# Graph attention on eight cores: odd units three slots behind the even ones, table steps of GpSimd ahead of a root

## The chip, the cores and the metric

The kernel runs on all 8 cores of one Trainium2 chip. Each core computes 1024 of the 8192 rows of the output and exchanges nothing with the others. The time is the device time of the slowest core in microseconds (us), as the median of several runs. One execution was also taken with the profiler; its page and trace are those of the slowest core, core 1.

## The reference

One graph attention layer over a dense adjacency, with a normed input and a residual:

```python
h = jnp.maximum(_layernorm(x, axis=-1), 0.0)
x = x + gat(h, adj, W, We, be, a_src, a_dst, Wr, br)

def gat(x, adj, W, We, be, a_src, a_dst, Wr, br):   # 8 heads of 32, n = 8192
    h = (x @ W.T).reshape(n, 8, 32)
    attn = s_src[:, None, :] + s_dst[None, :, :]     # from h with a_src, a_dst
    attn = attn + adj[:, :, None] * We[:, 0] + be
    attn = jnp.where((adj > 0)[:, :, None], attn, -jnp.inf)
    attn = softmax(leaky_relu(attn, 0.2), axis=1)
    return einsum('ijh,jhd->ihd', attn, h).reshape(n, 256) + x @ Wr.T + br
```

x is 8192 x 256, adj is 8192 x 8192, all in fp32. The large part is the score of every pair of nodes for each of 8 heads: on each core 8 x 1024 x 8192 scores, their exponentials and their products with h.

## The kernel before, in words

**The front (about 0 to 125 us).** A loop over t, the 64 tiles of 128 nodes of x. VectorE takes the statistics of a tile (`stat`, `aggregate`), GpSimd turns them into a scale and an offset for eight tiles at once (`root`, line 635 on: two short operations, a power of `halves`, two more), ScalarE norms the tile with them (`normal`, L776), TensorE transposes it (`flip_x`, L1287), ScalarE copies it back (`flipped`, L783), TensorE projects it (`project`, L1317; for the first eight tiles also the residual, L1325), and VectorE keeps the results (`rest`, L985 and L989, and `weigh`, L1011). For the first eight tiles `rest` adds `xb`, which GpSimd prepares (`with_residual`, L633), one tile two loop steps ahead. ScalarE's order is fixed too: while it waits for a root, the copies behind it wait. After four tiles are weighed SP stores them (`store_table`, L467). The last part of the front finds one `shift` for each head, with a few short steps between VectorE and TensorE, and then the exponentials begin. Meanwhile GpSimd also makes the adjacency tables of units 0, 1 and 2, in steps that the dict `TABLE_STEPS` places at a t of its loop.

**The middle part.** The adjacency of a core is cut into 44 units: four blocks of 256 output rows, each with 11 units of 6 tiles (units 0, 12, 23 and 34 have 4). For each unit GpSimd makes a table of two arrays, `tables(u, step)`: step 0 three operations on `pen` (L613, L615, L617), step 1 the array `up` (L621), steps 2 and 3 one sum each (L624, L627). The tables lie in a ring of three, so step 1 of unit u waits for the last score of unit u - 3 (`e_ready`). For each unit u and head m, in this order: TensorE adds the row terms into the bank `V[u % 2]` (`row`, six matmuls, L1370), VectorE makes the score from the bank and the table (`score`, L1045), ScalarE takes the exponential (`exp`, L836), and TensorE multiplies it with the table of h in `chunk`s (L1421 numerator, L1418 denominator). The first score of a unit waits for `tables_ready` of that unit. After a unit's last score the bank is filled for unit u + 2 from `raw`, four tiles by ScalarE (`inject`, L804) and two by VectorE (`inject_last`, L1133).

**What sets the order.** Units of even and odd number run interleaved. The function `slot(u, m)` gives each score a slot: an even unit takes every second slot from 16 (u // 2), an odd one every second slot from 16 (u // 2) + `STEP`. TensorE, VectorE and ScalarE all go through `ORDER`, which is sorted by slot; every engine is a queue in this order. `CHUNK_AT` says how many slots after a unit's first score its chunks begin, for even and for odd units; `chunks_until(slot)` issues those that are due behind each row. SP's loads are sorted by slots as well (`due`): `load_raw`, `load_pair`, `load_sel`. At the end of a block ScalarE copies the sums out (`keep`), TensorE turns them, VectorE divides and GpSimd adds the residual (`finish`, L715 on), after it has made the table of that unit.

At the junction between the two parts few matmuls are due. There `keep_warm(n)` (L1343) issues matmuls of zeros behind rows of unit 1, until the chunks begin.

Of the kernel before, what the change touches and what calls it, by code (L numbers as in the profile page):

```python
# [12 lines left out]
P = 128  # L13
# [7 lines left out]
T = N // P  # L21
# [32 lines left out]
XPARTS = [(0, 2), (2, 4)] + [(t, t + 4) for t in range(4, T, 4)]  # L54
XFIRST = 9
ROOTS = [(0, 2), (2, 4), (4, 8)] + [(t, t + 8) for t in range(8, T, 8)]
TABLE_STEPS = {7: (0, 0), 9: (0, 1), 10: (0, 2), 12: (0, 3), 14: (1, 0), 17: (1, 1), 20: (1, 2), 23: (1, 3),
               28: (2, 0), 33: (2, 1), 39: (2, 2), 47: (2, 3)}
SEL_AT = 1
LATE = 48  # L60
EARLY_ROWS = {LATE + 3 + 2 * m: m for m in range(H - 1)}
WARM = 4
STEP = 5
CHUNK_AT = (11, 10)


def slot(u, m):

    return 16 * (u // 2) + 2 * m + STEP * (u % 2)

# [5 lines left out]
def size_of(u):  # L76
    return SIZES[u // UB][u % UB]


def first_tile(u):  # L80
    return sum(SIZES[u // UB][:u % UB])
# [14 lines left out]
def chunk_order():  # L96

    found = []
    for u in range(NU):
        for part in range(2):  # L100
            start = slot(u, 0) + 8 * part + CHUNK_AT[u % 2]
            n, per = 0, size_of(u) // 2
# [14 lines left out]
def last_chunks(n):  # L117

    w = (n + 1) * UB - 1
    return slot(w, 0) + CHUNK_AT[w % 2]  # L120

# [15 lines left out]
def gat_layer(nc, x, adj_t, W, We, be, a_src, a_dst, br, W_t, Wr_t, out):  # L137
    ctx = ExitStack()
    with ctx:
# [38 lines left out]
        zeros = sb("zeros", [P, 512], BF16)  # L178
# [99 lines left out]
        flip = [V[1][:, 2 * IB:4 * IB], V[1][:, 4 * IB:]]  # L278
# [140 lines left out]
        def _(sp):  # L419
# [14 lines left out]
            def load_raw(u):  # L434
                ib, first, size = u // UB, first_tile(u), size_of(u)
                if u >= 2:
                    sp.wait_ge(tables_ready, u - 1)
                    sp.wait_ge(injected, u - 1)
                    if u >= 4:
                        sp.wait_ge(last_injected, u - 3)  # L440
                sp.dma_start(raw[:, u % 2, 0:size], adj_t[first * P:(first + size) * P, ib * IB:(ib + 1) * IB]
                             .rearrange("(n p) i -> p n i", p=P)).then_inc(adj_here[u % 2], 16)
# [36 lines left out]
                    sp.dma_start(row_dram.rearrange("t h j -> (t h) j"), q_full[:, 0:P]).then_inc(quarter_stored, 16)  # L479

            load_raw(0)
            for n in range(5, XFIRST):
                load_x(n)
            for b in range(NB):
                if b == OT // BT:
                    store_rs()
                if b:
                    store_table(b - 1)
                    if XFIRST + b - 1 < len(XPARTS):
                        load_x(XFIRST + b - 1)  # L490
                if b == 1:
                    load_raw(1)
                if b == 4:
                    sp.wait_ge(rs_stored, 16)
                    first = first_tile(2) * P
                    sp.dma_start(third_adj.rearrange("p (n i) -> p n i", i=IB),
                                 adj_t[first:first + size_of(2) * P, 0:IB].rearrange("(n p) i -> p n i", p=P))\
                      .then_inc(third_here, 16)
                for g in range(2):
                    if b == (g + 1) * QT // BT + 3:  # L500
                        store_quarter(g)
                first = b - QT // BT - 3
                if first == 0:
                    sp.wait_ge(quarter_stored, 64)
                    sp.wait_ge(drow_ones, 1)
                    for k in range(HS_RING):
                        sp.wait_ge(hs_stored[k], 16)
                if 0 <= first < 3:

                    for j in range(STRIPS):  # L510
                        sp.dma_start(drow[j * HALF + first * H:j * HALF + (first + 1) * H, :, :]
                                     .rearrange("h b (q j) -> h (b q) j", j=P),
                                     split_dram[first, 0:OT].rearrange("q h j -> h q j")).then_inc(drow_here, 16)
                elif 3 <= first < 3 + SEL_RING:
                    sp.wait_ge(sel_ready, 2 * (first - 2))
                    load_sel(first - 3)
                    for n in range(PAIR_RING - 4):
                        if min(PAIRS[n][0], SEL_RING - 1) == first - 3:
                            load_pair(n)
                if b == 14:  # L520
                    load_raw(2)
# [16 lines left out]
            def store_result(n):  # L538
# [7 lines left out]
            due += [(slot(u - SEL_RING, H - 1) + 1, load_sel, u) for u in range(SEL_RING, NU)]  # L546
            due += [(slot(PAIRS[n - PAIR_RING][0], 8) + CHUNK_AT[PAIRS[n - PAIR_RING][0] % 2] - 4, load_pair, n)
                    for n in range(PAIR_RING, len(PAIRS))]
# [40 lines left out]
        def _(gp):  # L589
# [11 lines left out]
            def tables(u, step):  # L601
                size = size_of(u) * IB
                here = third_adj if u == 2 else raw[:, u % 2].rearrange("p t i -> p (t i)")[:, 0:size]
                pens = pen[:, 0:size]
                down, up = tbl[:, u % TBL_RING, 0, 0:size], tbl[:, u % TBL_RING, 1, 0:size]
                if step == 0:
                    if u == 2:
                        gp.wait_ge(third_here, 16)
                    else:
                        gp.wait_ge(adj_here[u % 2], 16 * (u // 2 + 1))  # L610
                    if u:
                        gp.wait_ge(tables_ready, u)
                    gp.tensor_scalar(pens, here, NEAR, 0.0, ALU.min, ALU.max).then_inc(pen_step, 1)  # L613
                    gp.wait_ge(pen_step, 5 * u + 1)
                    gp.tensor_scalar(pens, pens, BIG, 1.0 / NEAR, ALU.mult, ALU.mult).then_inc(pen_step, 1)  # L615
                    gp.wait_ge(pen_step, 5 * u + 2)
                    gp.tensor_scalar(pens, pens, -BIG, 1.0, ALU.add, ALU.mult).then_inc(pen_step, 1)  # L617
                elif step == 1:
                    if u >= TBL_RING:
                        gp.wait_ge(e_ready, OP[(u - TBL_RING, H - 1)] + 1)  # L620
                    gp.tensor_scalar(up, here, -(1.0 + KAPPA), 0.0, ALU.mult, ALU.add).then_inc(pen_step, 1)  # L621
                elif step == 2:
                    gp.wait_ge(pen_step, 5 * u + 3)
                    gp.tensor_tensor(down, pens, here, ALU.add).then_inc(pen_step, 1)  # L624
                else:
                    gp.wait_ge(pen_step, 5 * u + 5)
                    gp.tensor_tensor(up, up, pens, ALU.add).then_inc(tables_ready, 1)  # L627
# [64 lines left out]
            for t in range(T):  # L692
                for g, (lo, hi) in enumerate(ROOTS):
                    if g >= 3 and hi <= stats_until(t) and (t == 0 or hi > stats_until(t - 1)):
                        root(g)
                if 2 <= t + 2 < OT:
                    with_residual(t + 2)
                for g in range(NQ - 1):
                    if t == (g + 1) * QT:
                        quarter(g)  # L700
                    if g < 2 and t == (g + 1) * QT + 9:
                        split(g)
                if t in TABLE_STEPS:
                    tables(*TABLE_STEPS[t])
            quarter(NQ - 1)
            split(NQ - 2)
            split(NQ - 1)
# [572 lines left out]
        def _(pe):  # L1280
            mm = nc.tensor.matmul
# [58 lines left out]
            def keep_warm(n):  # L1340

                for _ in range(n):
                    mm(num_bank[:, :], zeros[:, 0:P], zeros[:, :], start=False, stop=False, skip_group_check=True)  # L1343
# [32 lines left out]
            for t in range(T):  # L1376
# [11 lines left out]
                if t in EARLY_ROWS:  # L1388
                    row(0, EARLY_ROWS[t])

            pe.wait_ge(weighted, T)
            clear([V[1][:, j * 2 * IB:(j + 1) * 2 * IB] for j in range(STRIPS)]).then_inc(v_clear, 1)
            clear([num_bank[:, :]])
# [6 lines left out]
               start=True, stop=True).then_inc(range_back, 1)  # L1400
# [44 lines left out]
            for u, m in ORDER:  # L1445
                if u == 0:
                    continue
                row(u, m)
                if (u, m) == (1, 0):
                    pe.wait_ge(smax_spread, 1)  # L1450
                    turn_quarter(NQ - 2)
                    turn_quarter(NQ - 1)
                if (u, m) == (1, 3):
                    pe.wait_ge(quarter_kept, NQ)
                    clear([late_bank]).then_inc(late_clear, 1)
                if slot(u, m) < CHUNK_AT[0]:
                    keep_warm(WARM)
                chunks_until(slot(u, m))
                if slot(u, m) in TURNS:
                    turn_sums(*TURNS[slot(u, m)])  # L1460
                if slot(u, m) in WIPES:
                    n = WIPES[slot(u, m)]
                    pe.wait_ge(turn_read, 2 * n + 2)
                    clear([turned[n % 2]]).then_inc(turn_wiped, 1)
# [68 lines left out]
```

## Time and profile before

| | |
|---|---|
| median of 3 runs | 763.3 us (763.28 to 763.54) |
| profiled execution | 764.0 us, span of its slowest core 761.9 us |
| spans of the 8 cores | 758.1 to 761.9 us |
| busy: TensorE, VectorE, ScalarE, GpSimd | 94%, 90%, 84%, 79% of the span |
| mean granted clock of TensorE | 0.973 to 0.981 |
| score L1045 | 355 instructions, mean 1.686 us, busy 575.9 us |
| exp L836 | 352 instructions, mean 1.534 us, busy 533.3 us |
| chain that ended last | VectorE's score L1045 59% of the span |

The shares of busy time are means over stages with different limits. TensorE's busy time comes from a model of overlapping matmuls, so 94% does not mean that it works at its peak. The stretches of the windows view, and the waits in the timeline, say which engine was last in which stage. A timeline row tells when an instruction (or a run of equal ones) began, how long it took and, in brackets, how long the engine was idle ahead of it and who released it.

### The profile page before, as it was taken

The numbers are of one execution on the slowest core, as the hardware profiler recorded it, in microseconds if no ns is written. First come the engines' busy times: TensorE is split into PE (matmuls) and PEld (weight loads), VectorE is DVE, ScalarE is ACT, GpSimd is POOL, SyncE is SP. The second block draws the span as 40 slices with busy tenths as digits, with TensorE's granted clock in tenths as the row PEclk, the third lists the DMA queues.
The fourth block names the chain that finished last, engine by engine and source line by source line (L and its number), as shares of the span: only waits on it lengthen the run. The fifth ranks groups of instructions, "written<-read, shape, count | busy, mean of one in ns | idle before, by whom it ended". The sixth has DMA issues, their size and how long they took to land.

```text
span 761.9 us, 24419 instructions; the slowest of 8 cores (758.1 to 761.9 us)
## 1 busy us (share of the span) xinstructions
PE 718.5 (94%) x10739; PEld 324.0 (43%) x10739; DVE 685.6 (90%) x752; ACT 643.7 (84%) x586; POOL 604.1 (79%) x388
## 2 busy tenths in 40 slices
PE   7898797999999999899999999999999999999994
PEld 4676662343444344334444343343444433443442
DVE  4887477899999998999999989999999899999971
ACT  2465565999999998999999989999999989999970
POOL 5399732989889869899989779999987989998400
PEclk9999896999999999999999999999999999999997
DMA  6797665344344244254344344434424435434100
GB/s 176 196 273 201 170 182 152 81 117 133 98 128 135 86 124 125 86 165 126 101 129 118 98 121 118 127 120 131 119 87 130 124 95 145 130 90 130 46 17 19
DMA packets 103691, 94.27 MB, mean 124 GB/s; under 512 B 16024, under 2 KB 102808, under 8 KB 103576
## 3 DMA queue, kind: packets, MB, share of 16 engines
q1 hardware_dynamic: 102216, 91.83, 42.5%
q8 instruction: 87, 1.43, 0.8%
q10 hardware_dynamic: 1360, 0.79, 0.3%
q14 instruction: 28, 0.23, 0.1%
HBM read 81.03 MB, written 11.57 MB: 122 GB/s over the span
## 4 chain that ended last, share of the span: by engine, by line
DVE 65%; PE 16%; issue 7%; POOL 6%; ACT 3%; DMA 2%; DVEq 0%; ACTq 0%; POOLq 0%
DVE ps L1045 59%; PE den_bank L1418 4%; PE num_bank L1421 4%; DVE v L1133 3%; PE v L1370 2%; PE v L1317 2%; ACT ps L836 2%; DMA ps<-in_L_gnn_W_t_dram 1%; POOL ps L640 1%; DMA ps<-in_x_dram 1%; PE num_bank L1317 1%; PE v L1287 1%; POOL tbl L624 1%; POOL tbl L627 1%; POOL pen L615 1%
## 5 line engine op out<-in xcount | busy, mean ns | idle before, releaser
L1045 DVE SCALAR_TENSOR_TENSOR ps<-v,tbl 128x1536 f32<-128x1536 f32 (+1 forms) x355 | 575.9, 1686 | 13.2 <-PE v L1370 12.4
L836 ACT ACTIVATE ps<-ps,shift 128x1536 f32<-128x1536 f32 (+1 forms) x352 | 533.3, 1534 | 32.8 <-DVE ps L1045 12.0
L1421 PE MATMUL num_bank<-ps,table 128*32 128x256 f32 x4096 | 258.1, 384 | 0.0
L1418 PE MATMUL den_bank<-ps,table 128*1 128x256 f32 x4096 | 252.5, 378 | 0.0
L1421 PEld LDWEIGHTS num_bank<-ps,table 128*32 128x32 f32 x4096 | 115.8, 109 | 95.6 <-issue 37.2
L1370 PE MATMUL v<-drow,sel 27*128 27x256 bf16 x2048 | 140.6, 275 | 14.3 <-ACT v L804 10.0
L627 POOL TENSOR_TENSOR tbl<-tbl,pen 128x1536 f32<-128x1536 f32 (+1 forms) x44 | 149.4, 3396 | 3.3
L624 POOL TENSOR_TENSOR tbl<-pen,raw 128x1536 f32<-128x1536 f32 (+1 forms) x43 | 146.0, 3395 | 3.4
L1418 PEld LDWEIGHTS den_bank<-ps,table 128*1 128x1 f32 x4096 | 88.6, 83 | 112.6 <-issue 36.1
L1370 PEld LDWEIGHTS v<-drow,sel 27*128 27x128 bf16 x2048 | 41.0, 92 | 165.5 <-issue 100.2
L621 POOL TENSOR_SCALAR tbl<-raw 128x1536 f32<-128x1536 f32 (+1 forms) x43 | 62.1, 1443 | 34.4 <-DVE ps L1045 32.1
L613 POOL TENSOR_SCALAR pen<-raw 128x1536 f32<-128x1536 f32 (+1 forms) x43 | 61.4, 1428 | 7.2 <-POOL tbl L627 5.8
L615 POOL TENSOR_SCALAR pen<-pen 128x1536 f32<-128x1536 f32 (+1 forms) x44 | 63.5, 1442 | 3.6
L617 POOL TENSOR_SCALAR pen<-pen 128x1536 f32<-128x1536 f32 (+1 forms) x44 | 63.2, 1437 | 3.6
L1317 PE MATMUL v<-ps 128*128 128x280 f32 x184 | 53.4, 415 | 3.9 <-DVE stage L1011 3.1
L804 ACT ACTIVATE v<-raw 128x1024 f32<-128x1024 f32 (+2 forms) x44 | 44.3, 1006 | 10.2 <-DVE ps L1045 4.6
L783 ACT ACTIVATE ps<-v 128x256 f32<-128x256 f32 x64 | 24.4, 381 | 32.6 <-PE v L1287 32.3
L776 ACT ACTIVATE ps<-ps 128x256 f32<-128x256 f32 x64 | 37.8, 591 | 13.8 <-POOL ps L644 13.8
L1317 PEld LDWEIGHTS v<-ps 128*128 128x128 f32 x184 | 32.8, 198 | 10.3 <-issue 5.4
L1287 PE MATMUL v<-eye,ps 128*128 128x128 f32 x128 | 26.5, 291 | 8.5 <-ACT ps L776 7.3
L1133 DVE TENSOR_SCALAR v<-raw 128x512 f32<-128x512 f32 x42 | 29.2, 695 | 4.4
L715 POOL TENSOR_SCALAR inlo<-rsum 128x16 f32<-128x16 f32 x4 | 1.0, 255 | 38.8 <-DVE rsum L1149 38.6
(150 smaller groups left out, 282.4 us busy)
## 6 DMA issues: line engine op xcount, KB each, us to landing
table<-table_dram SPq DMA_DIRECT2D x128, 264.0 KB, 4.0
raw<-in_adj_dram SPq DMA_DIRECT2D x40, 768.0 KB, 5.7
ps<-in_x_dram SPq DMA_DIRECT2D x15, 512.0 KB, 9.0
table_dram<-stage SPq DMA_DIRECT2D x8, 528.0 KB, 5.0
table_dram<-table SPq DMA_DIRECT2D x8, 528.0 KB, 4.7
sel<-col_dram SPq DMA_DIRECT2D x256, 6.0 KB
raw<-in_adj_dram SPq DMA_DIRECT2D x4, 512.0 KB, 5.0
resid_dram<-ps SPq DMA_DIRECT2D x1, 1024.0 KB, 13.1
```

Source lines behind the costliest of these rows:

```text
L613: gp.tensor_scalar(pens, here, NEAR, 0.0, ALU.min, ALU.max).then_inc(pen_step, 1)
L615: gp.tensor_scalar(pens, pens, BIG, 1.0 / NEAR, ALU.mult, ALU.mult).then_inc(pen_step, 1)
L617: gp.tensor_scalar(pens, pens, -BIG, 1.0, ALU.add, ALU.mult).then_inc(pen_step, 1)
L621: gp.tensor_scalar(up, here, -(1.0 + KAPPA), 0.0, ALU.mult, ALU.add).then_inc(pen_step, 1)
L624: gp.tensor_tensor(down, pens, here, ALU.add).then_inc(pen_step, 1)
L627: gp.tensor_tensor(up, up, pens, ALU.add).then_inc(tables_ready, 1)
L836: nc.scalar.activation(here, here, ACT.Exp, bias=shift[:, m:m + 1], scale=scales[m]).then_inc(p_ready, 1)
L1045: ins = v.scalar_tensor_tensor(ps[:, u % 2, m, lo:hi], V[u % 2][:, lo:hi], 0.0, tbl[:, u % TBL_RING, bass.ds(which[m], 1), lo:hi].rearrang ...
L1317: ins = mm(proj_bank(t)[:, 0:C + LG], hnT[:, t % 4, c, :], wall[:, c, 0:C + LG], start=(c == 0), stop=(c == CK - 1))
L1370: ins = mm(V[u % 2][:, a * IB:(a + 1) * IB], sel[rows, s, r, m, :], drow[rows, ib, :], start=False, stop=False, skip_group_check=True)
L1418: ins = mm(DEN[part][g * D:g * D + 1, :], table[:, s, j, C + m:C + m + 1], p, start=False, stop=False, skip_group_check=True)
L1421: ins = mm(NUM[part][g * D:(g + 1) * D, :], table[:, s, j, m * D:(m + 1) * D], p, start=False, stop=False, skip_group_check=True)
```

## The change

Five things are changed. `STEP` goes from 5 to 3: odd units begin three slots behind the even ones. `CHUNK_AT` of odd units goes from 10 to 12. The steps of the first three tables stand at other loop steps of the front, some ahead of a root that they stood behind. `load_raw(1)` stands right behind `load_raw(0)` in SP's queue. At the junction five matmuls of zeros are added before a wait, and `keep_warm` issues 8 instead of 4.

```diff
-TABLE_STEPS = {7: (0, 0), 9: (0, 1), 10: (0, 2), 12: (0, 3), 14: (1, 0), 17: (1, 1), 20: (1, 2), 23: (1, 3),
...
+TABLE_STEPS = {3: [(0, 0), (0, 1)], 4: [(0, 2)], 5: [(0, 3)], 6: [(1, 0)], 9: [(1, 1)], 11: [(1, 2)], 13: [(1, 3)],
...
-STEP = 5
-CHUNK_AT = (11, 10)
+STEP = 3
+CHUNK_AT = (11, 12)
...
             load_raw(0)
+            load_raw(1)
             for n in range(5, XFIRST):
                 load_x(n)
...
-                if b == 1:
-                    load_raw(1)
...
-                if t in TABLE_STEPS:
-                    tables(*TABLE_STEPS[t])
+                for u, step in TABLE_STEPS.get(t, []):
+                    tables(u, step)
...
+            for _ in range(5):
+                mm(flip[(T - 1) % 2], zeros[:, 0:P], zeros[:, :], start=False, stop=False, skip_group_check=True)
             pe.wait_ge(weighted, T)
...
                 if slot(u, m) < CHUNK_AT[0]:
-                    keep_warm(WARM)
+                    keep_warm(2 * WARM)
```

VectorE's queue in the middle part, from the `inject_last` behind the last score of an even unit (into `v0`) on; `v0` and `v1` are the banks of even and odd units. Before:

```order
L1133 TENSOR_SCALAR v0<-raw 128x512
L1045 SCALAR_TENSOR_TENSOR ps<-v1,tbl 128x1536
L1045 SCALAR_TENSOR_TENSOR ps<-v0,tbl 128x1536
L1045 SCALAR_TENSOR_TENSOR ps<-v1,tbl 128x1536
L1045 SCALAR_TENSOR_TENSOR ps<-v0,tbl 128x1536
L1045 SCALAR_TENSOR_TENSOR ps<-v1,tbl 128x1536
L1133 TENSOR_SCALAR v1<-raw 128x512
L1045 SCALAR_TENSOR_TENSOR ps<-v0,tbl 128x1536
L1045 SCALAR_TENSOR_TENSOR ps<-v1,tbl 128x1536
```

The same place in the changed kernel, whose lines in this part have numbers lower by one:

```order
L1132 TENSOR_SCALAR v0<-raw 128x512
L1044 SCALAR_TENSOR_TENSOR ps<-v1,tbl 128x1536
L1044 SCALAR_TENSOR_TENSOR ps<-v0,tbl 128x1536
L1044 SCALAR_TENSOR_TENSOR ps<-v1,tbl 128x1536
L1132 TENSOR_SCALAR v1<-raw 128x512
L1044 SCALAR_TENSOR_TENSOR ps<-v0,tbl 128x1536
L1044 SCALAR_TENSOR_TENSOR ps<-v1,tbl 128x1536
```

The last row of each piece is the first score of the next odd unit, the one that waits for its table. Between the first row and it stand seven rows before, six of them scores, and five now, four of them scores.

GpSimd's queue in the front, from the end of the root of tiles 8 to 15 on (L644 and L643 are the last operation of a root, L633 and L632 the residual add of one tile, L613 and L612 the first operation of a table's step 0). Before:

```order
L644 TENSOR_SCALAR ps<-ps 128x8
L633 TENSOR_TENSOR ps<-ps 128x256 x3
L638 TENSOR_SCALAR ps<-ps 128x8
L640 TENSOR_TENSOR ps<-ps,halves 128x8
L642 TENSOR_TENSOR ps<-ps 128x8
L644 TENSOR_SCALAR ps<-ps 128x8
L613 TENSOR_SCALAR pen<-raw 128x1024
L615 TENSOR_SCALAR pen<-pen 128x1024
L617 TENSOR_SCALAR pen<-pen 128x1024
L621 TENSOR_SCALAR tbl<-raw 128x1024
```

And now:

```order
L643 TENSOR_SCALAR ps<-ps 128x8
L632 TENSOR_TENSOR ps<-ps 128x256
L612 TENSOR_SCALAR pen<-raw 128x1024
L614 TENSOR_SCALAR pen<-pen 128x1024
L616 TENSOR_SCALAR pen<-pen 128x1024
L620 TENSOR_SCALAR tbl<-raw 128x1024
L632 TENSOR_TENSOR ps<-ps 128x256
L623 TENSOR_TENSOR tbl<-pen,raw 128x1024
L632 TENSOR_TENSOR ps<-ps 128x256
L626 TENSOR_TENSOR tbl<-tbl,pen 128x1024
L612 TENSOR_SCALAR pen<-raw 128x1536
```

The whole table of unit 0 and step 0 of unit 1 now stand ahead of the root of tiles 16 to 23, and the residual adds of tiles 6 and 7 stand between the table's steps.

TensorE's queue at the junction (L1370 and L1369 are a row, L1347 and L1346 clear banks, L1343 and L1342 are `keep_warm`, L1397 and L1398 the first matmul towards `shift`). Before:

```order
L1370 MATMUL v<-drow,sel 128x256 x4
L1347 MATMUL v<-zeros 128x512 x3
L1347 MATMUL num_bank<-zeros 128x512
L1370 MATMUL v<-drow,sel 128x256 x4
L1343 MATMUL num_bank<-zeros 128x512 x2
L1397 MATMUL v<-eye,ends 32x128
```

And now:

```order
L1369 MATMUL v<-drow,sel 128x256 x4
L1391 MATMUL v<-zeros 128x512 x5
L1346 MATMUL v<-zeros 128x512 x3
L1346 MATMUL num_bank<-zeros 128x512
L1369 MATMUL v<-drow,sel 128x256 x4
L1342 MATMUL num_bank<-zeros 128x512 x2
L1398 MATMUL v<-eye,ends 32x128
```

The five added matmuls stand ahead of the clearing of the banks, which waits until the last tile is weighed.

## Rows read from the trace of the kernel before

**Rows 1.** The page's first line.

```profile
span 761.9 us, 24419 instructions; the slowest of 8 cores (758.1 to 761.9 us)
```

**Rows 2.** Windows, core 1: busy us (instructions) by engine, PEclk, DMA share, GB/s.

```profile
80.00:90.00 10.00, 9.33 (x35) 6.99 (x35) 4.69 (x20) 5.15 (x16) 9.23 (x14) 0.74 0.55 146
...
120.00:130.00 10.00, 6.98 (x30) 2.25 (x31) 7.08 (x23) 6.46 (x7) 0.00 (x0) 0.50 0.72 212
...
150.00:200.00 50.00, 48.96 (x842) 19.87 (x840) 49.68 (x33) 47.53 (x32) 44.75 (x22) 1.00 0.40 113
```

**Rows 3.** Timeline of VectorE: start us, us, engine line op.

```profile
196.03 0.69 DVE L1133 TENSOR_SCALAR v<-raw 128x512 f32<-128x512 f32 x1
196.63 8.40 DVE L1045 SCALAR_TENSOR_TENSOR ps<-v,tbl 128x1536 f32<-128x1536 f32 x5
205.15 0.69 DVE L1133 TENSOR_SCALAR v<-raw 128x512 f32<-128x512 f32 x1
...
224.24 0.69 DVE L1133 TENSOR_SCALAR v<-raw 128x512 f32<-128x512 f32 x1
```

**Rows 4.** Timeline of GpSimd, same period: steps 1 to 3 of an odd unit.

```profile
196.01 1.47 POOL L621 TENSOR_SCALAR tbl<-raw 128x1536 f32<-128x1536 f32 x1 [1.37 <-DVE ps L1045]
197.56 3.51 POOL L624 TENSOR_TENSOR tbl<-pen,raw 128x1536 f32<-128x1536 f32 x1
201.15 3.50 POOL L627 TENSOR_TENSOR tbl<-tbl,pen 128x1536 f32<-128x1536 f32 x1
```

**Rows 5.** Timeline of TensorE, same period: the first and the fifth row behind T.

```profile
197.39 0.39 PE L1370 MATMUL v<-drow,sel 27*128 27x256 bf16 x6
...
204.37 0.39 PE L1370 MATMUL v<-drow,sel 27*128 27x256 bf16 x6
```

**Rows 6.** Timelines of VectorE and GpSimd behind a `finish`.

```profile
478.58 0.69 DVE L1133 TENSOR_SCALAR v<-raw 128x512 f32<-128x512 f32 x1
...
480.49 1.48 POOL L621 TENSOR_SCALAR tbl<-raw 128x1536 f32<-128x1536 f32 x1
```

**Rows 7.** Timeline of GpSimd in the front.

```profile
27.82 2.09 POOL L633 TENSOR_TENSOR ps<-ps 128x256 f32<-128x256 f32 x3
34.91 0.55 POOL L638 TENSOR_SCALAR ps<-ps 128x8 f32<-128x8 f32 x1 [4.99 <-DVE ps L921]
...
37.84 1.04 POOL L613 TENSOR_SCALAR pen<-raw 128x1024 f32<-128x1024 f32 x1
...
42.99 2.36 POOL L624 TENSOR_TENSOR tbl<-pen,raw 128x1024 f32<-128x1024 f32 x1
...
47.86 0.20 POOL L638 TENSOR_SCALAR ps<-ps 128x8 f32<-128x8 f32 x1
...
50.60 1.47 POOL L613 TENSOR_SCALAR pen<-raw 128x1536 f32<-128x1536 f32 x1 [0.24 <-issue]
```

**Rows 8.** Timeline of SP: the issue of the third adjacency load.

```profile
49.17 1.03 SPq L496 DMA_DIRECT2D ps<-in_adj_dram  x1
```

**Rows 9.** DMA view: issues, KB each, median us to landing.

```profile
ps<-in_adj_dram SPq DMA_DIRECT2D x1, 768.0 KB, 10.5
```

**Rows 10.** Timeline of ScalarE in the front: two waits for a root.

```profile
65.38 0.60 ACT L776 ACTIVATE ps<-ps 128x256 f32<-128x256 f32 x1 [2.50 <-POOL ps L644]
...
78.81 0.60 ACT L776 ACTIVATE ps<-ps 128x256 f32<-128x256 f32 x1 [4.84 <-POOL ps L644]
```

**Rows 11.** Timeline of VectorE in the front: casts of `sel`.

```profile
34.73 0.66 DVE L1026 CAST sel<-step_pick 128x1024 bf16<-128x1024 f32 x1
...
38.14 1.28 DVE L1026 CAST sel<-step_pick 128x1024 bf16<-128x1024 f32 x1
```

**Rows 12.** Timelines of TensorE and ScalarE at the junction.

```profile
118.36 0.82 PE L1347 MATMUL v<-zeros 128*128 128x512 bf16 x3 [2.36 <-DVE table L1011]
...
123.18 1.91 PE L1343 MATMUL num_bank<-zeros 128*128 128x512 bf16 x4
...
124.20 7.39 ACT L836 ACTIVATE ps<-ps,shift 128x1024 f32<-128x1024 f32 x7 [3.54 <-DVE shift L1120]
```

More of the change, by code:

```diff
@@ L56 @@
 ROOTS = [(0, 2), (2, 4), (4, 8)] + [(t, t + 8) for t in range(8, T, 8)]
-TABLE_STEPS = {7: (0, 0), 9: (0, 1), 10: (0, 2), 12: (0, 3), 14: (1, 0), 17: (1, 1), 20: (1, 2), 23: (1, 3),
-               28: (2, 0), 33: (2, 1), 39: (2, 2), 47: (2, 3)}
+TABLE_STEPS = {3: [(0, 0), (0, 1)], 4: [(0, 2)], 5: [(0, 3)], 6: [(1, 0)], 9: [(1, 1)], 11: [(1, 2)], 13: [(1, 3)],
+               18: [(2, 0)], 25: [(2, 1)], 31: [(2, 2)], 40: [(2, 3)]}
 SEL_AT = 1
```

## The prediction, made before the changed kernel ran

> **What bounds the kernel now.** I read the page's top first: the profiled execution took 764.0 us, its span 761.9 [rows 1], and the three runs shown have a median of 763.3. All times below are sums against 764.0; the forecast is then lowered by the 0.7 between the two. Next the busy time by stage [rows 2]: from 150 to 200 us VectorE is busy 49.68 of 50 us, so the long middle part (about 150 to 725 us) is VectorE's, while in the stretches before 130 us no engine is full and the granted clock of TensorE drops to 0.74 and 0.50. Then one period of the middle part, the time in which one even and one odd unit are finished, on VectorE [rows 3]: an even unit's last score ends at 196.03 (I call this T), `inject_last` takes 0.60 to the next score, five scores and their drain take 8.52, the odd unit's `inject_last` stands at 205.15, and the next T is 224.24. That is 28.21 us with no idle time; a score has a pitch of (224.24 - 205.15 - 0.60) / 11 = 1.68. Whatever makes VectorE wait here lengthens the kernel one for one. Last the other engines of the same period. GpSimd waited 1.37 us for T and then ran steps 1 to 3 of the odd unit's table from 196.01 to 201.15 + 3.50 = 204.65, that is 8.64 us [rows 4]. TensorE's rows have a pitch of (204.37 - 197.39) / 4 = 1.745, 27.9 of the 28.2 us [rows 5]: nearly full, and in front of VectorE by about one row.
>
> **The odd units two slots earlier.** This term decides. `tables(u, 1)` waits for the last score of unit u - 3, because the ring has three tables; for an odd u that is an even unit, so the wait ends at T. The first score of u waits for `tables(u, 3)`. Between T and that first score VectorE has, before: 0.60 + 8.52 + 0.60 + 1.68 = 11.40 us of work against GpSimd's 8.64, a margin of 2.76 that nobody sees [rows 3, 4]. In the changed order three scores, not five, stand between the two `inject_last`, and one after them: 0.60 + 3 x 1.68 + 0.12 (drain) + 0.60 + 1.68 = 8.04 us. The table comes 0.60 later than that, and with the hand-over between two engines I count 0.65. No work on VectorE can fill it, since its queue is in order: behind the waiting score stand all scores and `inject_last` of both units, and ScalarE's `exp` and TensorE's chunks wait for those. TensorE does not hide it: it takes the new even row 1.36 us after T [rows 5], the odd unit's row stands three rows on, so it ends near T + 1.36 + 3 x 1.745 + 0.39 = T + 7.0, before VectorE gets there.
>
> How many: odd units 5 to 43 are 20. Unit 23 has four tiles, its steps are two thirds as long (5.8 us): no wait. Units 13, 25 and 35 follow the short units 12, 23 and 34, whose scores pass VectorE faster; there TensorE's pitch sets the pace and the wait of up to 1.7 is partly made up again: 0.5 each, 1.5 together. The other 16 make 16 x 0.65 = 10.4. After each of three blocks GpSimd also runs `finish`, and then comes late to step 1, before by 1.91 us at 478.58 [rows 6]; 2.76 covered that, now it adds to the wait, less what the waits ahead give back: 0.6 each, 1.8. Sum of the middle part: **+13.7 us**. Its ends: 7 where TensorE's lateness hides half of it, 18 where the hand-over is slow and lateness piles up.
>
> The other effects of the slot numbers cost nothing here. The odd chunks keep their slot (5 + 10 = 3 + 12 = 15), so the chunks' order against even units stays, and odd `exp` has two more slots before its chunk. The load of the next odd `raw`, on SP, now waits for the table of the unit before it (T + 8.6) and not only for `inject`; behind it stand loads for later chunks, which their own waits hold longer, and GpSimd wants the data only after all six steps of the even unit. The two `inject`s now stand three slots apart: ScalarE is 47.53 of 50 us busy [rows 2], so what the second one delays is made up in the eleven slots behind it. One row that stood alone at the end now stands alone at the start; the end is bound by TensorE's remaining chunks either way: 0, at most 1.
>
> **GpSimd's table steps in the front.** Steps of unit 0 move from behind the root of tiles 16 to 23 to between the residual adds of tiles 5, 6 and 7. Before, those three adds ran in one go from 27.82 to 29.9 [rows 7]. Now the add of tile 5 ends at 28.5; steps 0 and 1 take 42.99 - 37.84 = 5.15, so the add of tile 6 ends at 34.4; step 2 (2.4) comes before that of tile 7, ending at 37.5. VectorE's `rest` of both tiles waits for them: 4 to 5 us late. Then step 3 (2.4; both together 47.86 - 42.99 = 4.87) and unit 1's step 0 (three operations like that of 1.47, 4.7 with the gaps between): the root of tiles 16 to 23 begins at 44.6, not 34.91, and ends near 47.3 (a root takes 50.60 - 47.86 = 2.7); unit 1's other steps (8.6) and the next root end near 58.6, where before that root was done at 50.6. Unit 2's step 0 waits for the third adjacency load. It was issued at 49.17, behind the fourth table store, and took 10.5 to land [rows 8, 9]; that store is now 5 us late, so it lands near 64.5, step 0 ends at 69, the next root at 72. Before, ScalarE got this root at 65.38 [rows 10]: 6 us behind at that point. But the wait of 4.84 for the root after it, until 78.81, goes, since GpSimd is then free, and with it the slow clock that followed: 0.74 from 80 to 90 [rows 2] is 5.2 us at 1.2 GHz, about 3 us of loss. 6 - 4.8 - 3 = -2. I take **0**, because TensorE now stands idle near 32 to 35 us and may lose its clock there. Ends: -8 (the late steps cost nothing, both waits that ScalarE had and the slow stretch go) and +8 (6 late, and the clock falls again). The earlier load of `raw` for unit 1 stands ahead of four loads of x on SP; it lies inside these ends.
>
> Steps of the tables now run beside more of VectorE's casts of `sel` and statistics: one cast took 0.66 with no table step beside it and 1.28 with one [rows 11]. The Trainium skill, GPSIMD Engine Reference, section Specifications, says that GpSimd's SBUF interfaces are shared with VectorE and that they collide with VectorE instructions in a two-port mode or with two SBUF inputs. The trace agrees, with 1.28 against 0.66; by that rule the front would lose up to four times 0.6, 2.4 us, and by the sum above nothing.
>
> **The clock at the junction.** TensorE waited 2.36 us before 118.36 [rows 12], and from 120 to 130 the clock was 0.50. The five added matmuls fill about 1.1 us of that wait. If the clock holds, the steps up to `shift` get shorter (the row and the two `keep_warm` matmuls at 1.2 GHz take 0.2 and 0.6 too long, two small matmuls 0.2 each), so the `exp`s that begin at 124.20 and run without a break begin about 1.0 earlier; the chunks of unit 1 wait for these, so 1.0 is the gain and shorter waits of single scores behind them count for nothing. If it doesn't hold, eight matmuls at 1.91 / 4 = 0.48 (four took 1.91) make 3.8 us and hold back the next row. **-1.0**, ends -2.5 and +4.
>
> **Sum.** 764.0 + 13.7 + 0 - 1.0 = 776.7, less 0.7: **776.0 us**.
>
> **Rivals.**
> *The wait is hidden (faster).* TensorE is 27.9 of 28.2 us full. If the odd unit's row comes later than T + 8.2, VectorE waits for the row anyway and the table is no longer last: the middle part costs 0, and -2 and -1 of the other terms are left: 763.3 - 3 = 760. It decides once the row is 1.2 us later than the 7.0 worked out. For it: TensorE's small margin. Against: its row ran a full score ahead of VectorE throughout [rows 3, 5].
> *The front repays much.* Late adds hidden, all waits for roots gone: 776 - 8 = 768. For it: those waits are in the trace; against: the adds sit on VectorE's path.
> *The front or the clock costs.* +8 in the front, or eight slow matmuls at four rows: 780 to 784. For it: the third load, and the new idle time of TensorE near 33 us.
> *The change does less than it says:* GpSimd's steps are ready by another route. The ring of three tables excludes it; about 763.
>
> **How the numbers follow.** Forecast 0.74 (770 to 781), hidden wait 0.06, large gain in front 0.08, costly front or clock 0.10, nothing 0.02. The range 767 to 783 leaves out the first rival, the last, and the tails of the two fronts. A measurement of this kernel tells 0.2% (1.5 us) from no change. Faster 0.07 (the hidden wait and a rest of the front's gain), same 0.04, slower 0.89.
>
> **What would show it.** In the middle part VectorE's first score of each odd unit idles about 0.65 us, released by GpSimd's last table step, some 16 times, more after the three `finish`; the period is 28.9 instead of 28.2 and GpSimd's wait at step 1 grows from 1.4 to 2. In the front GpSimd's adds of tiles 6 and 7 end near 34 and 37, and ScalarE's wait of 4.84 is gone. From 120 to 130 us the clock is near 1. The forecast is wrong if the period stays at 28.2, or if the front differs by more than 8 us.

## The result, and the profile after

The changed kernel takes 777.7 us (median of 3 runs, 777.41 to 778.62) against 763.3 before: 1.018 times the time, 95% interval 1.017 to 1.020, slower by 14.4 us. The forecast was 776.0 and slower. The profiled execution has a span of 776.6 us on its slowest core, core 7, where before it was 761.9 on core 1 [rows 1]. Some executions run with a lower clock on one die and take up to 25 us longer; times, ratios and tables below leave them out. First the page after: its first line, the chain of waits that ended last, and VectorE's score (busy us and mean ns, then the idle time ahead of it and what ended most of it).

```profile
span 776.6 us, 24469 instructions; the slowest of 8 cores (769.9 to 776.6 us)
...
DVE 43%; POOL 31%; PE 15%; issue 5%; DMA 3%; ACT 1%; DVEq 0%; ACTq 0%; SPq 0%; POOLq 0%
DVE ps L1044 39%; POOL tbl L623 10%; POOL tbl L626 10%; POOL tbl L620 4%; PE den_bank L1419 4%; PE num_bank L1422 3%; PE v L1316 3%; PE v L1369 2%; POOL pen L616 2%; POOL pen L614 1%; POOL pen L612 1%; DMA ps<-in_adj_dram 1%; DMA ps<-in_L_g
...
L1044 DVE SCALAR_TENSOR_TENSOR ps<-v,tbl 128x1536 f32<-128x1536 f32 (+2 forms) x355 | 577.2, 1685 | 23.7 <-POOL tbl L626 12.2
```

The score is as fast as before, 1685 ns against 1686. What is new is GpSimd in the chain: its three table operations (L620, L623, L626) hold 24% of the span. VectorE's waits for the last table step sum to 12.2 us, and before there were none.

Now one period, VectorE first. It answers to [rows 3].

```profile
199.71 0.69 DVE L1132 TENSOR_SCALAR v<-raw 128x512 f32<-128x512 f32 x1
200.31 5.08 DVE L1044 SCALAR_TENSOR_TENSOR ps<-v,tbl 128x1536 f32<-128x1536 f32 x3
205.50 0.69 DVE L1132 TENSOR_SCALAR v<-raw 128x512 f32<-128x512 f32 x1
206.10 1.75 DVE L1044 SCALAR_TENSOR_TENSOR ps<-v,tbl 128x1536 f32<-128x1536 f32 x1
208.34 20.06 DVE L1044 SCALAR_TENSOR_TENSOR ps<-v,tbl 128x1536 f32<-128x1536 f32 x12 [0.49 <-POOL tbl L626]
228.51 0.69 DVE L1132 TENSOR_SCALAR v<-raw 128x512 f32<-128x512 f32 x1
```

GpSimd in the same period, against [rows 4].

```profile
199.69 1.47 POOL L620 TENSOR_SCALAR tbl<-raw 128x1536 f32<-128x1536 f32 x1 [1.99 <-DVE ps L1044]
201.24 3.50 POOL L623 TENSOR_TENSOR tbl<-pen,raw 128x1536 f32<-128x1536 f32 x1
204.82 3.49 POOL L626 TENSOR_TENSOR tbl<-tbl,pen 128x1536 f32<-128x1536 f32 x1
```

The two fences are one loop. VectorE's score frees the table at 199.7, GpSimd makes the new one until 204.82 + 3.49 = 208.31, and at 208.34 VectorE goes on. The period is 228.51 - 199.71 = 28.80 us where it was 28.21. GpSimd waited 1.99 at step 1 (forecast: 2), not 1.37.

To see where the 14 us are, I divided the profiled execution of each core into parts: up to the first `exp`; from there to the last score of unit 2 ("junction"); to the last score of unit 40 ("middle"); and to TensorE's last matmul ("tail"). Behind that matmul the result is still stored, and the execution ends. Means over the eight cores:

| us | first `exp` (range over cores) | junction | middle | tail | behind it |
|---|---|---|---|---|---|
| before | 123.3 (121.5 to 124.8) | 43.6 | 536.9 | 49.7 | 6.6 |
| after | 122.0 (119.0 to 125.2) | 45.2 | 549.5 | 49.9 | 6.4 |
| difference | -1.3 | +1.6 | +12.6 | +0.2 | -0.2 |
| difference of the slowest cores (7 after, 1 before) | +1.0 | +2.1 | +12.6 | +0.2 | -1.2 |

The mean span of the cores grows by 12.9, that of the slowest core by 14.7. The front is shorter by 1.3 in the mean, but not on the core that is last. GpSimd in the front on core 7 after, against [rows 7]:

```profile
33.21 0.72 POOL L632 TENSOR_TENSOR ps<-ps 128x256 f32<-128x256 f32 x1
...
36.20 0.73 POOL L632 TENSOR_TENSOR ps<-ps 128x256 f32<-128x256 f32 x1
...
44.29 0.52 POOL L637 TENSOR_SCALAR ps<-ps 128x8 f32<-128x8 f32 x1
...
65.10 1.47 POOL L612 TENSOR_SCALAR pen<-ps 128x1536 f32<-128x1536 f32 x1 [3.94 <-DMA ps<-in_adj_dram]
```

ScalarE there, its waits for roots, against [rows 10]:

```profile
47.63 0.60 ACT L775 ACTIVATE ps<-ps 128x256 f32<-128x256 f32 x1 [1.65 <-POOL ps L643]
58.82 0.60 ACT L775 ACTIVATE ps<-ps 128x256 f32<-128x256 f32 x1 [1.80 <-POOL ps L643]
72.31 0.60 ACT L775 ACTIVATE ps<-ps 128x256 f32<-128x256 f32 x1 [3.63 <-POOL ps L643]
```

The residual adds of tiles 6 and 7 end at 33.9 and 36.9 (forecast 34.4 and 37.5), the root of tiles 16 to 23 begins at 44.3 (44.6), and the third adjacency load lets GpSimd go at 65.1 (64.5). The wait of 4.84 before 78.81 is gone. In its place ScalarE waits 3.63 at 72.31 on this core, and the clock falls behind that wait. Windows of core 7 after (columns as in [rows 2]):

```profile
72.00:74.00 2.00, 1.04 (x4) 0.83 (x5) 0.00 (x0) 1.70 (x6) 1.70 (x5) 0.87 0.88 181
74.00:76.00 2.00, 2.00 (x7) 1.39 (x6) 0.71 (x3) 0.81 (x4) 1.85 (x3) 0.50 0.75 172
76.00:78.00 2.00, 2.00 (x9) 1.55 (x8) 1.29 (x6) 1.15 (x5) 1.84 (x3) 0.78 0.73 97
```

TensorE at the junction after, against [rows 12]:

```profile
117.88 1.25 PE L1391 MATMUL v<-zeros 128*128 128x512 bf16 x5
120.30 0.82 PE L1346 MATMUL v<-zeros 128*128 128x512 bf16 x3 [1.17 <-DVE table L1010]
...
123.89 1.89 PE L1342 MATMUL num_bank<-zeros 128*128 128x512 bf16 x8
128.32 0.61 PE L1369 MATMUL v<-drow,sel 27*128 27x256 bf16 x6 [2.54 <-DVE ps L1044]
128.86 3.19 PE L1342 MATMUL num_bank<-zeros 128*128 128x512 bf16 x8
```

ScalarE there, the first exponentials:

```profile
125.19 7.38 ACT L835 ACTIVATE ps<-ps,shift 128x1024 f32<-128x1024 f32 x7 [2.58 <-DVE shift L1119]
```

The zeros held the clock at full speed up to 126 us: eight of them took 1.89 us, where before four took 1.91. ScalarE's wait for the shift fell from 3.54 to 2.58. After the next idle time, 2.54 us before 128.32, the clock fell after all and eight took 3.19. So it went on five cores. On cores 1, 4 and 5 it stayed at full speed behind the same idle time. TensorE on core 1:

```profile
125.72 0.39 PE L1369 MATMUL v<-drow,sel 27*128 27x256 bf16 x6 [2.55 <-DVE ps L1044]
126.05 1.90 PE L1342 MATMUL num_bank<-zeros 128*128 128x512 bf16 x8
```

The next row waits for these eight, and VectorE's next score for that row. VectorE on core 1 and on core 7:

```profile
128.64 1.76 DVE L1044 SCALAR_TENSOR_TENSOR ps<-v,tbl 128x1536 f32<-128x1536 f32 x1 [0.21 <-PE v L1369]
...
132.53 1.76 DVE L1044 SCALAR_TENSOR_TENSOR ps<-v,tbl 128x1536 f32<-128x1536 f32 x1 [1.29 <-PE v L1369]
```

### The profile page after: what moved, and what is told of

It reads as the page before. It is cut to its first block, busy times and chain, and to the rows that moved or that the text cites. A ratio compares the mean times of both kernels' runs of the same rounds, so it can differ in the third digit from the quotient of the medians.

```text
span 776.6 us, 24469 instructions; the slowest of 8 cores (769.9 to 776.6 us)
## 1 busy us (share of the span) xinstructions
PE 719.1 (93%) x10764; PEld 323.7 (42%) x10764; DVE 688.2 (89%) x752; ACT 643.6 (83%) x586; POOL 604.1 (78%) x388
## 4 chain that ended last, share of the span: by engine, by line
DVE 43%; POOL 31%; PE 15%; issue 5%; DMA 3%; ACT 1%; DVEq 0%; ACTq 0%; SPq 0%; POOLq 0%
DVE ps L1044 39%; POOL tbl L623 10%; POOL tbl L626 10%; POOL tbl L620 4%; PE den_bank L1419 4%; PE num_bank L1422 3%; PE v L1316 3%; PE v L1369 2%; POOL pen L616 2%; POOL pen L614 1%; POOL pen L612 1%; DMA ps<-in_adj_dram 1%; DMA ps<-in_L_gnn_W_t_dram 1%; PE v L1286 1%; PE num_bank L1316 1%
## 5 line engine op out<-in xcount | busy, mean ns | idle before, releaser
L1044 DVE SCALAR_TENSOR_TENSOR ps<-v,tbl 128x1536 f32<-128x1536 f32 (+2 forms) x355 | 577.2, 1685 | 23.7 <-POOL tbl L626 12.2
L1369 PE MATMUL v<-drow,sel 27*128 27x256 bf16 x2048 | 139.3, 273 | 26.3 <-ACT v L803 14.9
L626 POOL TENSOR_TENSOR tbl<-tbl,pen 128x1536 f32<-128x1536 f32 (+1 forms) x44 | 149.1, 3388 | 3.3
L623 POOL TENSOR_TENSOR tbl<-pen,raw 128x1536 f32<-128x1536 f32 (+1 forms) x43 | 146.0, 3396 | 3.4
L1369 PEld LDWEIGHTS v<-drow,sel 27*128 27x128 bf16 x2048 | 40.7, 92 | 178.1 <-DVE ps L1044 87.0
L620 POOL TENSOR_SCALAR tbl<-raw 128x1536 f32<-128x1536 f32 (+1 forms) x43 | 61.7, 1435 | 49.4 <-DVE ps L1044 47.4
L612 POOL TENSOR_SCALAR pen<-raw 128x1536 f32<-128x1536 f32 (+1 forms) x43 | 61.7, 1434 | 7.1 <-POOL tbl L626 5.9
L1316 PEld LDWEIGHTS v<-ps 128*128 128x128 f32 x184 | 32.2, 195 | 12.6 <-issue 6.6
```

The source lines that it names most:

```text
L1044: ins = v.scalar_tensor_tensor(ps[:, u % 2, m, lo:hi], V[u % 2][:, lo:hi], 0.0, tbl[:, u % TBL_RING, bass.ds(which[m], 1), lo:hi].rearrang ...
L1316: ins = mm(proj_bank(t)[:, 0:C + LG], hnT[:, t % 4, c, :], wall[:, c, 0:C + LG], start=(c == 0), stop=(c == CK - 1))
L1369: ins = mm(V[u % 2][:, a * IB:(a + 1) * IB], sel[rows, s, r, m, :], drow[rows, ib, :], start=False, stop=False, skip_group_check=True)
```

## Experiments

Each ratio is against runs of the kernel before on the same chip. "Mean of cores" is the mean span of the eight cores over the runs; the time itself is set by the slowest core.

**The slots alone, and all but the slots.** e1 is the changed kernel with the slots put back, e2 the kernel before with the new slots only.

```diff
-STEP = 3            e1, in the changed kernel
-CHUNK_AT = (11, 12)
+STEP = 5
+CHUNK_AT = (11, 10)

-STEP = 5            e2, in the kernel before
-CHUNK_AT = (11, 10)
+STEP = 3
+CHUNK_AT = (11, 12)
```

> The changed kernel with STEP and CHUNK_AT as before (5 and 11, 10); the front's table steps, the early load of raw and the zeros at the junction stay. Theory of the table (the first score of an odd unit waits for GpSimd, which needs 8.64 us from T on, against 8.04 on VectorE): the middle part falls back to 28.21 us a period, 12.6 us less, and the junction has one lone row less, 1 to 2 us; 762 to 764 us. Rival, the front and the junction cost most of the 14.4 us: 770 us or more.

> The kernel before with STEP 3 and CHUNK_AT (11, 12) alone. Theory of the table: 12.6 us in the middle part and 1 to 2 us for one more lone row, 776 to 778 us, with the wait for GpSimd's last table step at the same 17 places. Rival, front and junction: less than 770 us.

e1: 764.1 us, ratio 0.9998 (0.9986 to 1.001). e2: 778.9, ratio 1.0186 (1.0154 to 1.0217). In e1 the junction takes 43.6, the middle 536.9 and the tail 49.7, as before; in e2 45.3, 549.5 and 49.9, as after. VectorE's waits for the last table step in e2 (us in total, times, longest) have the figures of the changed kernel:

```profile
DVE ps L1045 <- POOL tbl L627: 12.2, 17, 1.3
```

So the whole loss belongs to the slots. The other edits together are worth nothing that the time shows.

**Is it the table?** e3 is the changed kernel with step 1 of a table written to an idle buffer ahead of the wait for the ring, so that only steps 2 and 3 (7.1 us) stand behind T. e4 goes the other way: the last operation of step 0 also stands behind that wait, 1.55 us more.

```diff
+    neg = logits.rearrange(...)[:, 0:size] if u >= TBL_RING else up      (e3)
...
     elif step == 1:
+        gp.tensor_scalar(neg, here, ...).then_inc(pen_step, 1)
+    elif step == 2:
         if u >= TBL_RING:
             gp.wait_ge(e_ready, OP[(u - TBL_RING, H - 1)] + 1)
-        gp.tensor_scalar(up, here, ...).then_inc(pen_step, 1)
-    elif step == 2:
...
-        gp.tensor_tensor(up, up, pens, ALU.add)
+        gp.tensor_tensor(up, neg, pens, ALU.add)

-        gp.tensor_scalar(pens, pens, -BIG, 1.0, ...)      (e4)
-    elif step == 1:
         if u >= TBL_RING:
             gp.wait_ge(e_ready, OP[(u - TBL_RING, H - 1)] + 1)
+        gp.tensor_scalar(pens, pens, -BIG, 1.0, ...)
+    elif step == 1:
```

> The changed kernel, in which step 1 of a table (from unit 3 on) goes into a buffer of its own and so runs ahead of the wait for the ring; only steps 2 and 3 stand behind T, 3.51 + 3.50 + 0.08 = 7.1 us. Slots, chunks and injects are as in the changed kernel. Theory of the table: 7.1 is less than 8.04, no wait for the table is left in the middle part, the period is 28.2, and the time 777.7 - 12.6 = 765 us. Rival, the two injects three slots apart or the chunks' new distance hold VectorE back and the table is only last by chance: another wait takes its place, the period stays near 28.8 and the time at 775 us or more.

> The changed kernel with the wait for the ring one operation earlier, ahead of the last operation of step 0: 1.55 us more of GpSimd's work stand behind T, 10.2 us. Theory of the table: each wait grows by 1.55 us, from 0.59 to 2.14 a period; over 18 to 20 odd units 28 to 31 us more, about 806 us; and GpSimd's idle time for T grows. Rival (something else sets the period): 778 us.

e3: 766.7 us, ratio 1.0039 (1.0027 to 1.0051); the waits for tables are all but gone (0.7 us over the middle). e4: 809.0, ratio 1.0582 (1.0538 to 1.0627). One wait in e4, in VectorE's timeline:

```profile
209.16 20.06 DVE L1044 SCALAR_TENSOR_TENSOR ps<-v,tbl 128x1536 f32<-128x1536 f32 x12 [2.14 <-POOL tbl L626]
```

And all of them in its waits (us in total, times, longest):

```profile
DVE ps L1044 <- POOL tbl L626: 42.0, 19, 3.0
```

0.49 became 2.14, that is 1.65 more for 1.55 more behind T, and the middle grew by 28.6. The loop from VectorE to GpSimd and back sets the period of the changed kernel, one for one. But e3 did not come back to 764: its middle takes 539.7, 2.8 more than before, with a period of 28.38 instead of 28.21. TensorE in e3, two rows:

```profile
201.41 0.39 PE L1370 MATMUL v<-drow,sel 27*128 27x256 bf16 x6
203.59 0.39 PE L1370 MATMUL v<-drow,sel 27*128 27x256 bf16 x6 [0.39 <-ACT v L804]
```

The pitch of 1.745 [rows 5] is 2.18 here, because TensorE waits for ScalarE's `inject` of the odd unit. 16 x 1.745 + 0.4 = 28.3: TensorE could be the bound that the table had covered.

**Is that rest TensorE's?** e8 is e3 and e9 is e1, each with the same eight denominator matmuls of every odd unit left out.

```diff
                 p = ps[:, u % 2, m, a * IB:(a + 1) * IB]
+                if is_den and a == 1 and u % 2:
+                    continue
```

> As e3_step1_ahead (STEP 3, no wait for a table), and TensorE is relieved: of every odd unit the eight denominator matmuls of one tile are left out, about 0.8 us of TensorE a period. The disputed point is what makes e3's period 28.38 us when VectorE's own work is 28.21. Theory: TensorE, whose 16 rows at 1.745 and one wait of 0.39 for ScalarE's inject add up to 28.3; with 0.8 less it falls back behind VectorE, the period is 28.21 and the time 764 to 765, about 2.5 under e3's 767.15. Rival: ScalarE or VectorE itself; then the period stays at 28.38 and the time at 766 to 767.

> The control of that: as e1_slots_back (STEP 5), with the same eight denominator matmuls of every odd unit left out. Theory: VectorE bounds the middle part there, so the period stays at 28.21 and the middle part at 536.9; only the tail, which is TensorE's, and the few TensorE-paced units behind short ones get up to 2 us shorter: 762 to 764 against 764.11. Rival: TensorE paces the middle part here too; then 0.8 a period is seen, 745 to 750.

e8: 764.3 us, ratio 1.0003 (0.9993 to 1.0013). e9: 760.8, ratio 0.9959 (0.9945 to 0.9973). VectorE in e8, two ends of even units:

```profile
198.25 0.69 DVE L1133 TENSOR_SCALAR v<-raw 128x512 f32<-128x512 f32 x1
...
226.47 0.69 DVE L1133 TENSOR_SCALAR v<-raw 128x512 f32<-128x512 f32 x1
```

The same in e9:

```profile
196.99 0.69 DVE L1132 TENSOR_SCALAR v<-raw 128x512 f32<-128x512 f32 x1
...
225.20 0.69 DVE L1132 TENSOR_SCALAR v<-raw 128x512 f32<-128x512 f32 x1
```

The regular period fell from 28.38 to 28.22 though TensorE now waits 0.93 for the same `inject`; in e9 it stayed at 28.21. So TensorE, nearly full and with one more wait, is the second bound of the new slots. The control was not quite quiet: its middle got shorter by 2.2, at the ends of blocks and behind short units, where TensorE sets the pace with either slots, and its time fell below the 762 expected. e8 keeps 2.5 us over e9 in the middle, in the mean of the cores 1.3 of it in the two periods around unit 25, 0.9 at units 13 and 35 and 0.5 behind the two other `finish`. What sets the pace there stays open; on three cores one period around unit 25 takes 29.48 against 27.54, with a wait of VectorE for a row of 1.08 us in it.

**The front and the zeros, each alone.** e5 is the kernel before with the new `TABLE_STEPS` and the earlier `load_raw(1)`, e6 the kernel before with the zeros.

```diff
-TABLE_STEPS = {7: (0, 0), 9: (0, 1), ...       (e5)
+TABLE_STEPS = {3: [(0, 0), (0, 1)], 4: [(0, 2)], ...
             load_raw(0)
+            load_raw(1)

+            for _ in range(5):                  (e6)
+                mm(flip[(T - 1) % 2], zeros[:, 0:P], zeros[:, :], ...)
...
-                    keep_warm(WARM)
+                    keep_warm(2 * WARM)
```

> The kernel before with only the new places of GpSimd's table steps in the front and the earlier load_raw(1); STEP, the chunks and the junction as before. Theory: the new places take away the longest wait for a root (4.84 us) but put table steps of 10 us ahead of the root of tiles 16 to 23, and the two about cancel. The mean over the cores of the first exponential, 123.27 us before and 121.2 to 122.0 where all front edits and the junction's were made (of which the junction gave 1.0), should stand near 122.3, and the time at 762.5 to 764. Rival: the front's move is a gain by itself that the junction's eight zeros eat: 760 to 761. Second rival: it is a loss that the junction's zeros repay: 765 to 766.

> The kernel before with only the junction's zeros: five matmuls ahead of the wait, and eight instead of four behind each lone row. Theory: the clock holds up to the shift, the wait of ScalarE for the shift shrinks by 1.0 us (3.54 to about 2.6), the exponentials begin 1.0 earlier in the mean of the cores (122.3) and nothing behind them moves: 762 to 763.3. Rival: eight zeros behind a row that found the clock down hold the next row back and scores wait for it: 765 or more.

e5: 764.1 us, ratio 1.0003 (0.9991 to 1.0014). e6: 762.3, ratio 0.997 (0.996 to 0.9981), by the ratio a gain of 2.3. Mean of cores, and the spread from the fastest core to the slowest, over the runs:

| us | mean of cores | spread | slowest |
|---|---|---|---|
| before | 760.3 | 4.1 | 762.4 |
| e5, front alone | 759.7 | 5.4 | 762.2 |
| e6, zeros alone | 758.6 | 3.2 | 760.2 |
| e1, both | 759.1 | 6.0 | 762.0 |

(e1 ran on another chip; the kernel before has 760.4, 3.9 and 762.3 there.) The new front gains 0.5 in the mean, but the cores lie further apart, so the slowest gains 0.2; with it, the zeros' gain is lost too. In the mean of the cores the two together give 1.3 where one by one they give 0.5 and 1.7. Part of that shows in e5's trace: without any added zeros ScalarE's wait for the shift, 3.46 to 3.76 on all eight cores before, is 2.58 or 2.59 on three. There the zeros have nothing left to gain.

```profile
119.65 7.39 ACT L835 ACTIVATE ps<-ps,shift 128x1024 f32<-128x1024 f32 x7 [2.59 <-DVE shift L1119]
```

The spread has a place. In the changed kernel GpSimd waits for the third adjacency load on every core, 0.56 to 4.08 us, ahead of the root of tiles 32 to 39. Core 7's wait of 3.94 stands above; core 0 has the shortest:

```profile
60.15 1.47 POOL L612 TENSOR_SCALAR pen<-ps 128x1536 f32<-128x1536 f32 x1 [0.56 <-DMA ps<-in_adj_dram]
```

From ScalarE's end of the wait for the root of tiles 8 to 15 to the first `exp`, core 7 takes 97.5 us and core 0 93.0; the cores with waits of 0.6 to 1.2 take 93.0 to 93.2, those with 2.6 take 94.6, those with 4 take 97.5 and 97.7, and only these two lose the clock behind that wait. (The cores come to that root up to 3.7 us apart.) Before, GpSimd reached this load on no core before it had landed.

**A third plan of the front.** e7 is e1 (old slots, with the zeros) with other places for the table steps: residual adds first, roots ahead of steps not yet needed, and the steps of unit 2 behind the roots.

```diff
-TABLE_STEPS = {3: [(0, 0), (0, 1)], 4: [(0, 2)], 5: [(0, 3)], 6: [(1, 0)], 9: [(1, 1)], 11: [(1, 2)], 13: [(1, 3)],
-               18: [(2, 0)], 25: [(2, 1)], 31: [(2, 2)], 40: [(2, 3)]}
+TABLE_STEPS = {5: [(0, 0), (0, 1)], 7: [(0, 2), (0, 3), (1, 0)], 14: [(1, 1), (1, 2)], 22: [(1, 3)],
+               30: [(2, 0)], 31: [(2, 1)], 38: [(2, 2)], 46: [(2, 3)]}
```

> The changed kernel with STEP 5 and the chunks as before, and a third plan of the front: table steps stand in GpSimd's queue so that the residual adds of tiles 6 and 7 go ahead of them and every root goes ahead of the steps that are not yet needed. Theory: the residual adds end near 30 us again (33.9 and 36.9 with the change), the root of tiles 16 to 23 begins near 35 (44.3), the waits of ScalarE for roots of over 2 us go, and the front is 3 to 8 us shorter than in either kernel: 755 to 760. Rival: the front is bound by VectorE and by the loads of x and not by roots; then the first exponential stays near 121 us and the time at 762 to 764.

e7: 757.2 us (756.06 to 757.55), ratio 0.9907 (0.989 to 0.9923): it beats both kernels, by 7.1 and 20. The first `exp` comes at 117.1 in the mean (115.9 to 119.0), and the spread of the spans over the runs is 2.9. GpSimd in its front, on its slowest core:

```profile
29.94 2.09 POOL L632 TENSOR_TENSOR ps<-ps 128x256 f32<-128x256 f32 x3
...
37.48 0.56 POOL L637 TENSOR_SCALAR ps<-ps 128x8 f32<-128x8 f32 x1 [0.62 <-DVE ps L920]
...
72.31 1.47 POOL L612 TENSOR_SCALAR pen<-ps 128x1536 f32<-128x1536 f32 x1
```

Two windows of the same core (columns as in [rows 2]):

```profile
70.00:80.00 10.00, 10.00 (x53) 7.89 (x52) 9.11 (x37) 7.75 (x22) 9.28 (x10) 1.00 0.76 169
80.00:90.00 10.00, 9.32 (x49) 7.35 (x48) 7.52 (x33) 7.09 (x20) 8.21 (x14) 1.00 0.81 245
```

The adds run in one go again, the root of tiles 16 to 23 starts when VectorE's sums are there (0.62), GpSimd comes to the third load without a wait, and the clock is 1.00 where it was 0.74 before [rows 2]. Of ScalarE's waits for roots over 1 us behind 20 us only that for tiles 8 to 15 is left. Roots and the clock did bound the front; it needed the order of steps, not their earliest place.

## Why the forecast came out where it did

**The wait per odd unit.** The mechanism was right and the term a little too large. Forecast 0.65 a period, measured 28.80 - 28.21 = 0.59: the table really comes 0.6 late and the hand-over adds almost nothing (GpSimd's end 208.31, VectorE's start 208.34). On core 7 against core 1 before, twelve regular periods in the middle gave 0.54 to 0.60, together 7.0. The three behind a `finish` gave 1.22, 1.25 and 1.30 against 1.25. Units 13 and 35 gave 0.36 each and the two periods around unit 25 1.09, against 1.5 for the three. That makes the 12.6, under a forecast of 13.7; unit 43's wait falls behind the last score of unit 40 and is hidden in the tail.

**The step that failed: one lone row.** The prediction wrote "One row that stood alone at the end now stands alone at the start; the end is bound by TensorE's remaining chunks either way: 0, at most 1". The junction and the tail cost 1.6 + 0.2 in the mean. From the first `exp` to the last score of unit 2 VectorE now makes 23 scores where it made 22, and behind the last score of unit 40 it makes 18 where it made 19. The tail is TensorE's and returns nothing. At the start the score stands on VectorE's path, and its price hangs on the clock. The 1.6 is a mean of two values: 0.8 on cores 1, 4 and 5, where the clock stayed up, and 2.0 to 2.1 on the other five, where the eight zeros took 2.6 to 3.2 us and the next row came late. All cores of e3, e4 and e8 fall into the same two groups. In e2, without the added zeros, it is 1.9 on six cores of eight, at the low clock. With the old slots (e1, e6) the junction takes 43.6 whatever the clock does. Only one end of the move was priced, and the prediction's own case for the zeros, that slow ones "hold back the next row", came true on five cores.

**A cost that was judged free: the two `inject`s.** The prediction let ScalarE make up their delay "in the eleven slots behind it". e3, e8 and e9 show that TensorE waits for the second one, 0.39 a period, and has no room for it: 0.17 a period. In the changed kernel the table is later still and covers it. Whoever mends the table alone finds it.

**The front and the clock.** Forecast 0 and -1.0; measured up to the first `exp` -1.3 in the mean, but +1.0 on the slowest core. The single times of the front's rows came out within 1 us, and by e5 its sum is 0 in the time. The zeros alone gave -1.2 at the first `exp` in the mean of the cores (122.07 against 123.28) and -2.3 in the time. The part that failed is that the two would add: together they give nothing in the time (e1). One timeline stood for eight cores, and the new wait for a DMA, forecast on core 1 alone, differs from core to core by 3.5 us.

**The sum.** The forecast's terms make 12.7, and the spans of the slowest cores differ by 14.7. Against the forecast, 2.0 came on top up to the first `exp` (+1.0 instead of -1.0) and 2.3 at the junction and the tail; 1.1 was missing in the middle, and 1.2 behind the last matmul, where core 1 before took 7.6 us (6.6 in the mean of the cores), which no run explains. So the middle part's 12.6 of 13.7 is the mechanism, and that the total came within 2 us is partly luck: misses of 4.3 and of 2.3 stand against each other.

**Table steps beside VectorE.** The Trainium skill, GPSIMD Engine Reference, section Specifications, has GpSimd's SBUF interfaces shared with VectorE. The trace agrees in kind: on core 7 after the change three casts of `sel` that met table steps took 0.89, 0.95 and 1.91 us (0.66 with none beside them [rows 11]). One operation of step 0 beside each of the first two took 1.36 (128x1024) and 1.72 (128x1536), where others of their shapes took 1.04 and 1.47. What this costs in the time no run shows by itself: e5's time is that of the kernel before, with the gains of the new places in it.

**Rivals.** A wait hidden by TensorE's lateness did not come: the odd unit's row stood at 206.57, ahead of the table's 208.31. The large gain in the front did not come with this plan, though e7 shows that there was one. The costly front or clock came in small: the clock fell again near 36 us on five cores, near 74 on two and at the junction on five. That the change does nothing is excluded by the waits for the table, 12.2 us in 17 places where there were none.

## What to carry to other kernels

A ring buffer turns the order of one engine into a deadline for another: between the event that frees a slot and the first use of the refilled slot there must be more work than the refill takes, and a reordering that cuts this work to 8.04 us against 8.64 costs the difference every time. When a row moves from one end of a pipeline to the other, price both ends, and look for the next bound below the one you see (here TensorE at 28.38 under the table's 28.80). On eight cores compare the spread as well as the mean: a step that waits for a DMA can come late on some cores only (0.56 to 4.08 us here), and the slowest core sets the time.

## What the runs showed that was not expected

The same idle time did not always cost the clock. One place is the junction above (2.54 or 2.55 us on every core, clock kept on three); here is a second. In the changed kernel TensorE waits for the residual add of tile 6 on every core, 3.33 or 3.34 us on seven and 3.10 on one. Behind it the clock stayed at 1.00 (2.4 GHz) on cores 0, 3 and 7 and fell to 0.50 to 0.55 in its slowest window of 2 us (1.2 GHz) on the other five. The row of core 7:

```profile
34.44 1.13 PE L1324 MATMUL den_bank<-ps 128*128 128x256 f32 x4 [3.33 <-DVE ps L988]
```

The Trainium skill, TensorE: Matmul & The Clock Gate, Part 1, says that the clock gate is free-running and that how many matmuls run at the slow clock is therefore run-variable. The eight cores of this execution agree with that. So the trace of one core can't tell whether a wait of this size costs the clock, and a kernel is safer without it: in e7 TensorE waits 0.8 us at most for these adds on cores 0 and 1, and the clock reads 1.00 there.
